# Decoder layer: the arithmetic of the weight units moves from GpSimd to VectorE, and the last pair moves between the output tiles

## What was changed

The ratio, the product and the low half go from GpSimd to VectorE. The ratio reads the transposed weights from PSUM itself, so ScalarE's copy is gone; the second rounding pass (subtracting the rounding constant) becomes part of the product. ScalarE's rounding and high half move to an earlier place in the odd head, ahead of the value copies. GpSimd keeps the gathers and the stores. The transposes of the 17th pair move from ahead of the eight output tiles to between the fourth and the fifth, and VectorE's work for that pair is spread over the fifth to the seventh.

```diff
--- before.py
+++ after.py
@@ -262,9 +262,9 @@
         b_full, a_hi, a_lo = sem("b_full"), sem("a_hi"), sem("a_lo")
         out_full, x_added = sem("out_full"), sem("x_added")
         p_low, value_low = sem("p_low"), sem("value_low")
-        idx_loaded, u_in, u_full, u_copied = sem("idx_loaded"), sem("u_in"), sem("u_full"), sem("u_copied")
+        idx_loaded, u_in, u_full = sem("idx_loaded"), sem("u_in"), sem("u_full")
         u_max, u_scaled, rec_ready, u_ratio = sem("u_max"), sem("u_scaled"), sem("u_rec_ready"), sem("u_ratio")
-        u_round, u_whole, u_quant, u_hi, u_lo = (sem(n) for n in ("u_round", "u_whole", "u_quant", "u_hi", "u_lo"))
+        u_round, u_quant, u_hi, u_lo = (sem(n) for n in ("u_round", "u_quant", "u_hi", "u_lo"))
 
 
         def pj_base(h):
@@ -368,19 +368,7 @@
                         pool.dma_start(scratch[u][r, :], unit16[0:d.n, u].rearrange("p a k -> p (a k)")).then_inc(u_stored, 16)
 
             gather(0)
-            for p, d in enumerate(PAIRS):
-                pool.wait_ge(rec_ready, p + 1)
-                pool.wait_ge(u_copied, p + 1)
-                for u in d.parts:
-                    ins = nc.gpsimd.tensor_tensor(d.columns(unit_w, u), d.columns(unit_w, u), d.spread(u_rec, u), ALU.mult)
-                ins.then_inc(u_ratio, 1)
-                pool.wait_ge(u_whole, p + 1)
-                for u in d.parts:
-                    ins = nc.gpsimd.tensor_tensor(d.columns(unit_w, u), d.columns(unit_w, u), d.spread(u_scale, u), ALU.mult)
-                ins.then_inc(u_quant, 1)
-                pool.wait_ge(u_hi, p + 1)
-                nc.gpsimd.tensor_tensor(unit16[0:d.n, :, 1, 0:d.w], unit_w[0:d.n, :, 0:d.w], unit16[0:d.n, :, 0, 0:d.w],
-                                        ALU.subtract).then_inc(u_lo, 1)
+            for p in range(len(PAIRS)):
                 store(p)
                 if p + 1 < len(PAIRS):
                     gather(p + 1)
@@ -389,19 +377,12 @@
         def _(act):
             def hi_of(dst, src, scale=WS):
                 return nc.scalar.activation(dst, src, ACT.Copy, scale=scale)
-
-            def unit_copy(p):
-                d = PAIRS[p]
-                act.wait_ge(u_max, p + 1)
-                hi_of(unit_w[0:d.n, :, 0:d.w], TBW[0:d.n, :, 0:d.w], 1.0).then_inc(u_copied, 1)
 
             def unit_round(p):
                 d = PAIRS[p]
                 w = unit_w[0:d.n, :, 0:d.w]
                 act.wait_ge(u_ratio, p + 1)
                 nc.scalar.activation(w, w, ACT.Copy, scale=WS, bias=ROUND).then_inc(u_round, 1)
-                act.wait_ge(u_round, p + 1)
-                nc.scalar.activation(w, w, ACT.Copy, scale=1.0, bias=-ROUND).then_inc(u_whole, 1)
 
             def unit_high(p):
                 d = PAIRS[p]
@@ -485,8 +466,6 @@
                         act.wait_ge(lk_roped, n + 1)
                         for c in range(2):
                             take_swapped(base, k + 2 + c, lk_raw, lk_swap, c)
-                    if n % 2:
-                        unit_copy(n // 2)
                     act.wait_ge(shifted, n + 1)
                     nc.scalar.activation(s_sb[:, :, :], s_sb[:, :, :], ACT.Exp, scale=SCALE).then_inc(exp_done, 1)
                     if not (last and h >= HB - 2):
@@ -496,6 +475,9 @@
                     if a == 1 and not (last and g == 1):
                         act.wait_ge(kv_loaded, (it * 2 + g + 2) * 32)
                         hi_of(kv16[:, 0], kv_raw[:, :]).then_inc(kv_hi, 1)
+                    if n % 2:
+                        unit_round(n // 2)
+                        unit_high(n // 2)
                     if more:
                         take(base, k + 4, lv[:, (h + 1) % 2, 0, 0:4, :], 1 / WS)
                     for kind in range(2):
@@ -503,8 +485,6 @@
                         hi_of(pT[:, 0, 4 * kind:4 * kind + 4, :], TB[kind][:, :, :], PS).then_inc(t_free, 1)
                     if more:
                         take(base, k + 5, lv[:, (h + 1) % 2, 0, 4:8, :], 1 / WS)
-                    if n % 2:
-                        unit_round(n // 2)
                     for j in range(4):
                         act.wait_ge(b_full, n * 4 + j + 1)
                         hi_of(head_slots(0, j // 2, g, a, j % 2), pairs(AB[j]), 1 / PS).then_inc(a_hi, 1)
@@ -514,12 +494,9 @@
                         act.wait_ge(o_loaded, (it * 2 + g + 1) * 32)
                         for part in range(2):
                             hi_of(o16[:, 0, part * GROUP:(part + 1) * GROUP], o_raw[:, part]).then_inc(o_hi, 1)
-                    if n % 2:
-                        unit_high(n // 2)
 
             for it in range(ITERS):
                 body(it, it == ITERS - 1)
-            unit_copy(HEADS // 2)
             unit_round(HEADS // 2)
             unit_high(HEADS // 2)
 
@@ -622,6 +599,24 @@
                                         ALU.mult, ALU.max).then_inc(u_scaled, 1)
                 dve.wait_ge(u_scaled, p + 1)
                 nc.vector.reciprocal(u_rec[0:d.n, :, nb], u_scale[0:d.n, :, nb]).then_inc(rec_ready, 1)
+                dve.wait_ge(rec_ready, p + 1)
+                for u in d.parts:
+                    ins = nc.vector.tensor_tensor(d.columns(unit_w, u), d.columns(TBW, u), d.spread(u_rec, u), ALU.mult)
+                ins.then_inc(u_ratio, 1)
+
+            def unit_product(p):
+                d = PAIRS[p]
+                dve.wait_ge(u_round, p + 1)
+                for u in d.parts:
+                    ins = nc.vector.scalar_tensor_tensor(d.columns(unit_w, u), d.columns(unit_w, u), ROUND,
+                                                         d.spread(u_scale, u), ALU.subtract, ALU.mult)
+                ins.then_inc(u_quant, 1)
+
+            def unit_low(p):
+                d = PAIRS[p]
+                dve.wait_ge(u_hi, p + 1)
+                nc.vector.tensor_tensor(unit16[0:d.n, :, 1, 0:d.w], unit_w[0:d.n, :, 0:d.w], unit16[0:d.n, :, 0, 0:d.w],
+                                        ALU.subtract).then_inc(u_lo, 1)
 
             def body(it, first, last):
                 own.enter(PRO, it, D_BODY)
@@ -673,6 +668,8 @@
                     if not (last and h >= HB - 2):
                         dve.wait_ge(wt_hi, n + 3)
                         lo_of(w16[:, h % 2, 1], w_raw[:, h % 2], w16[:, h % 2, 0], WS).then_inc(wt_lo, 1)
+                    if n % 2:
+                        unit_product(n // 2)
                     if more:
                         dve.wait_ge(pj_free, base + k + 4)
                         dve.wait_ge(lk_roped, n + 1)
@@ -696,6 +693,8 @@
                         dve.wait_ge(a_hi, n * 4 + j + 1)
                         lo_of(head_slots(1, j // 2, g, a, j % 2), pairs(AB[j]),
                               head_slots(0, j // 2, g, a, j % 2), 1 / PS).then_inc(a_lo, 1)
+                    if n % 2:
+                        unit_low(n // 2)
                 if last:
                     assert own.n == D_BODY - 6, (own.n, D_BODY)
                 else:
@@ -704,8 +703,13 @@
             for it in range(ITERS):
                 body(it, it == 0, it == ITERS - 1)
             o_low(2 * ITERS - 1)
-            unit_scales(HEADS // 2)
             for t in range(NT):
+                if t == 4:
+                    unit_scales(HEADS // 2)
+                if t == 5:
+                    unit_product(HEADS // 2)
+                if t == 6:
+                    unit_low(HEADS // 2)
                 x_add(t, out_before(ITERS, 0) + t)
 
         @block.tensor
@@ -856,7 +860,7 @@
                         lv_step(base, k + 4, 1 - par, 0)
                     pe.wait_ge(p_ready, n + 1)
                     if n % 2:
-                        pe.wait_ge(u_copied, n // 2 + 1)
+                        pe.wait_ge(u_ratio, n // 2 + 1)
                     for kind in range(2):
                         pe.wait_ge(t_free, it * T_BODY + 2 * h + kind + 1)
                         for j in range(4):
@@ -882,14 +886,16 @@
                                                            start=(i == 0), stop=(i == 2))
                                     if u == NT - 1 and i == 2:
                                         ins.then_inc(b_full, 1)
-                    if n % 2 == 0 or n == HEADS - 1:
-                        unit_transposes((n + 1) // 2)
+                    if n % 2 == 0:
+                        unit_transposes(n // 2)
 
             for it in range(ITERS):
                 body(it, it == 0, it == ITERS - 1)
             pe.wait_ge(a_lo, HEADS * 4)
             pe.wait_ge(o_lo, 4 * ITERS)
             for t in range(NT):
+                if t == NT // 2:
+                    unit_transposes(HEADS // 2)
                 if t >= 2:
                     pe.wait_ge(x_added, out_before(ITERS, 0) + t - 1)
                 out_tile(1, t)
```

## The program it belongs to

```python
x = x + _L0_attn_ref(_layernorm(x), w_q, w_k, w_v, w_o, w_lq, w_lk, w_lv, w_lo)
x = x + _L0_xattn_ref(_layernorm(x), ctx_4096, ctx_4096, Wq, Wk, Wv, Wo, bo, g)
x = x + _L0_ffn_ref(_layernorm(x), w_gate, w_up, w_down, ri_in, ri_mid)

def _L0_attn_ref(x, ...):                 # 32 heads of 128, 8 key heads
    q, k, v = x @ w_q, x @ w_k, x @ w_v
    lq = x @ w_lq
    lk, lv = lq @ w_lk, x @ w_lv
    q, k, lk = rope(q), rope(k), rope(lk)
    return causal(q, k, v) @ w_o + causal(q, lk, lv) @ w_lo

def _int4_block_qdq(w):                   # on w[:, reorder_index], BLK = 16
    wb = w.reshape(out, C // BLK, BLK)
    s = jnp.maximum(jnp.max(jnp.abs(wb), axis=-1, keepdims=True) / 7.0, 1e-08)
    q = jnp.round(jnp.clip(wb / s, -8.0, 7.0)) * s
```

## The kernel as it stood

| | |
|---|---|
| time, median of 3 runs | 1697.48 us (1693.89 to 1703.9) |
| profiled execution, its own time | 1694.64 us |
| its span | 1692.9 us |
| TensorE busy (PE) | 1476.2 us, 87% |
| VectorE busy (DVE) | 1279.1 us, 76% |
| ScalarE busy (ACT) | 837.1 us, 49% |
| GpSimd busy (POOL) | 432.7 us, 26% |

### Its profile

One profiled execution on the slowest core, in us unless ns is written; L12 is line 12 of the kernel. 1 busy time (PEld: TensorE's weight loads), 2 busy tenths in 40 slices (PEclk: granted clock), 3 DMA queues, 4 the chain that ended last, 5 costly groups with the idle time before them and its releaser, 6 DMA issues. The chain is left out here.

```text
span 1692.9 us, 33379 instructions
## 1 busy us (share of the span) xinstructions
PE 1476.2 (87%) x13796; PEld 906.3 (54%) x13796; DVE 1279.1 (76%) x1845; ACT 837.1 (49%) x1348; POOL 432.7 (26%) x325
## 2 busy tenths in 40 slices
PE   5878899999999999999999995768889878998476
PEld 3556557566566566566565662334444444665233
DVE  5687977787787787787787773288999874776996
ACT  3574564554655655656556442067767732221221
POOL 2031340340340340331332234044344200211000
PEclk9998999999999999999999997979999978999689
DMA  5111211211220220220211100110111010000000
GB/s 173 45 35 41 95 44 39 90 51 30 90 67 16 90 67 15 86 64 15 95 49 37 54 23 21 55 31 23 47 45 46 14 67 7 0 0 1 7 19 25
DMA packets 79887, 77.04 MB, mean 46 GB/s; under 512 B 15696, under 2 KB 61520, under 8 KB 79760
## 3 DMA queue, kind: packets, MB, share of 16 engines
q1 hardware_dynamic: 70944, 52.46, 10.3%
q0 software_dynamic: 8672, 22.56, 4.2%
q10 hardware_dynamic: 144, 0.16, 0.0%
HBM read 64.61 MB, written 10.55 MB: 44 GB/s over the span
## 5 line engine op out<-in xcount | busy, mean ns | idle before, releaser
L721 PE MATMUL OB<-o,aT 128*128 128x512 f16 x1536 | 343.7, 385 | 2.1 <-DVE o L531 2.1
L721 PEld LDWEIGHTS OB<-o,aT 128*128 128x128 f16 x1536 | 152.4, 99 | 190.2 <-issue 12.2
L721 PE MATMUL PJ<-w,XT 128*128 128x128 f16 x3072 | 188.6, 223 | 6.2 <-ACT lk_swap L391 6.2
L721 PEld LDWEIGHTS PJ<-w,XT 128*128 128x128 f16 x3072 | 183.4, 100 | 15.6 <-ACT lk_swap L391 8.7
L721 PE MATMUL PJ<-XT,w 128*128 128x512 f16 x768 | 171.5, 379 | 5.0 <-DVE lv L531 4.3
L391 ACT ACTIVATE lv<-PJ 128x512 f16<-128x512 f32 x64 | 38.1, 596 | 276.9 <-PE PJ L721 276.9
L375 POOL TENSOR_TENSOR unit_in<-unit_in,u_rec 128x1024 f32<-128x1024 f32 (+2 forms) x19 | 32.0, 1688 | 452.6 <-ACT unit_in L391 452.6
L721 PEld LDWEIGHTS PJ<-XT,w 128*128 128x128 f16 x768 | 73.4, 98 | 89.5 <-issue 6.1
L1102 POOL TENSOR_TENSOR x_qs<-x_qs,x_qsum 128x1024 f32<-128x1024 f32 x32 | 60.9, 1902 | 140.8 <-DVE x_qsum L1175 140.8
L665 DVE TENSOR_REDUCE k_raw<-s_sb 128x16 f32<-128x1024 f32 x32 | 39.0, 1220 | 75.4 <-ACT s_sb L491 75.4
L1899 PE MATMUL f_YB<-wd_ffn,f_hT 128*128 128x512 f16 (+1 forms) x264 | 68.7, 426 | 21.4 <-DVE f_hT L1789 21.4
(11 more groups left out here) (237 smaller groups left out, 3171.4 us busy)
## 6 DMA issues: line engine op xcount, KB each, us to landing
w_raw<-w_q SPq DMA_DIRECT2D x32, 256.0 KB, 2.7
w_raw<-w_lv SPq DMA_DIRECT2D x32, 256.0 KB, 3.7
o_raw<-w_o SPq DMA_DIRECT2D x8, 1024.0 KB, 5.9
o_raw<-w_lo SPq DMA_DIRECT2D x8, 1024.0 KB, 10.1
scratch<-unit POOLq DMA_DIRECT2D x20, 256.0 KB, 3.0
p_down<-scratch_d SPq DMA_DIRECT2D x4, 688.0 KB, 7.3
X<-x SPq DMA_DIRECT2D x8, 256.0 KB, 5.7
kv_raw<-w_k SPq DMA_DIRECT2D x8, 256.0 KB, 4.3
```

What stands on the lines that cost most here:

```text
L721: last = nc.tensor.matmul(out, lhs(a), rhs(b), start=(n == 0), stop=(n == 3 * len(pairs) - 1))
```

## Forecast, written ahead of the run

It took TensorE as the limit in attention, other engines costing time only where TensorE waits. From 1697 us, less 12 (tail), less 12 (boundaries), plus 2 (added work) gave 1675; it stated 1674 us, range 1662 to 1690.

## On the chip

Faster: a run takes 2.3% less time than it did.

The changed kernel takes 1657.68 us (median of 4 runs, 1656.12 to 1661.5) against 1700.42 us (4 runs, 1693.89 to 1703.9): a ratio of 0.9774, 95% interval 0.975 to 0.9798.

The account below looks back on a forecast made before the run.

Parts of the forecast that it names:

- the tail: End of attention: TensorE's 20.07 us wait for the last gather shrinks to about 8 us, giving 12 us.
- the group boundaries: After every fourth head: TensorE's waits for query copies sum to 18.3 us, of which 12 come back.
- VectorE's new work: Three passes per pair, 3.7 us in every second head, fall largely into idle time; 2 us charged.
- The charge for the early heads: Most of the 2 us charged for VectorE's added passes, as early heads have no output tiles to hide behind.
- GpSimd's arithmetic was off the path: Attention heads: claimed that GpSimd's arithmetic was off the path; no size of its own was given.

## Review

### Why the prediction had the right places and too small a gain

The prediction said that the kernel becomes faster by about 22 us: 12 in the tail, 12 of 18.3 us of waits at the group boundaries, less 2 us for VectorE's new work (1675 us by this sum; it stated 1674). It became faster by 38.7 us in the profiled executions (1692.9 to 1654.2), 4 us outside the range by its runs.

The main cause of the gain: ScalarE no longer rounds the weight unit and makes its high half between a head's attention product and its copies of the next head's queries out of PSUM (the query copies). The seven heads behind a boundary between groups of four, where the split of the output weights stands in the same place, went from 224.2 to 202.3 us, 21.9 us; TensorE's waits for the query copies went from 18.3 to 3.8 us. With rounding and high half put back there and the arithmetic still on VectorE, its product and low half moved behind them, those heads took 14.6 us more than in the changed kernel, others 20.2 us more, and the kernel 1687.93 us. With the high half alone put back, and VectorE's low half behind it, the seven heads took 2.5 us more, so the high half by itself is little of it. The second cause is the tail, 13.7 us.

- **The boundaries: 12 us predicted, 21.9 measured.** This is the step that failed: the prediction took 12 of the 18.3 us of waits as the whole gain and put TensorE's clock at nothing. The waits themselves were a little under-sized: three passes left ScalarE's path there (one rounding pass gone, two passes of 1.05 and 1.07 us moved), against waits of 2.21 and up to 1.01 us in a row. Where the clock was full before, a boundary head gained 1.99 and 1.92 us; six times that is 12. The seventh, head 4, is another case: its query copies had cost 0.31 us, and TensorE waited 2.10 us there for VectorE's low halves of the output weights, slowed to 6.41 us beside GpSimd's low half; both waits are gone. That makes some 14 us of waits, an estimate from these heads. The rest, some 8 us, is TensorE's clock. Behind the waits of one boundary head the kernel before was granted 0.50, the level of 1.2 GHz, from 310 to 315 us and did 13 matrix products; the changed kernel at the same place was granted 1.00, 2.4 GHz, and did 25. The 48 products of two output tiles took 12.89 us there and now 10.53. In five of the seven heads a wait cost its own length and then again what ran slowly behind it.
- **The tail: 12 us predicted, 13.7 measured.** The term was right: TensorE waits 7.85 us for the low halves of the output weights instead of 20.07 us for the gather. With the tail moved alone, this stretch gained 12.8 us. But the gains overlap, which the prediction's sum left out: with the old tail in the changed kernel the gather lands sooner, since the pair before it is done sooner, and the wait is 15.04 us, so that the tail's move is worth only 7.1 us there. With ScalarE's order changed alone the wait was 10.2 us, GpSimd's arithmetic still in place.
- **VectorE's new work: 2 us charged, no net cost.** VectorE is busy for 51.4 us more, yet the odd heads from 5 to 29 take 26.69 us before and after, to 0.02 us. The three passes fell into time that VectorE waited anyway: its idle time ahead of the scores fell from 57.7 to 36.5 us and that ahead of the sum over the exponentials from 75.4 to 51.6, together 45 of the 51.4. The charge for the early heads was right in kind: in heads 1 and 3, without output tiles, the attention product came 7.14 us behind the transposes of the probabilities instead of 6.00, 2.3 us for both. That these two heads still came out even (0.47 us shorter, 0.44 us longer) is luck: TensorE had waited 2.16 us in each behind a VectorE operation that took 2.84 us beside GpSimd's product and now takes 1.22, which the prediction didn't count.
- **"GpSimd's arithmetic was off the path": nearly right for the kernel before, but incomplete.** It held only as long as GpSimd ran beside operations of VectorE that it didn't disturb. In heads 1 and 3 and ahead of head 4 it did: three VectorE steps took 1.6, 1.6 and 1.9 us longer beside it, some 5 us in all, an estimate from these durations. With ScalarE's order changed alone, and GpSimd still doing the arithmetic, the boundary heads gained 29.0 us, but the odd heads lost 47.1, since two of VectorE's operations in each took 3.0 us instead of 1.2 beside GpSimd's, and the kernel took 1709.92 us, slower by a ratio of 1.0076. So the move to VectorE is what makes ScalarE's better order affordable; with ScalarE's rounding and high half at their old places it gained less than the tail alone (1687.93 us, against 1678.5 with the tail moved alone).

What stays open: the start, until the first scores, is 1.4 us shorter in the changed kernel's trace. It lies ahead of all work that the change touches, and the six experiments show 65.0 to 68.5 us there; it is counted as scatter.

### What to carry to other kernels

Where the engine that sets the end shows a short wait, see what the engine named there did in the microseconds before, and move that work to where the same engine idles; then look at the granted clock behind the wait, which can cost as much again. Before moving an operation, see what will run beside it, here on VectorE and GpSimd: an order that gained 29 us in one place lost 47 in another, until the arithmetic left GpSimd. Two changes that shorten the same wait don't add up, so measure each within the other too.

### What the hardware showed

- VectorE operations with two operands in SBUF, started while a GpSimd operation ran, took 2.96 and 3.03 us instead of 1.22 and 1.23, and ended 1.07 to 1.09 us behind it. In all 13 such heads between 200 and 1000 us the two took 2.95 to 3.04 us. One that had started 0.16 us ahead of GpSimd's operation took its usual 1.21 us. In the kernel before, operations with one of two operands in PSUM that started 0.44 us behind GpSimd's product kept their usual time (1.29 us for two).
- Two waits of TensorE of 2.21 and 1.01 us with 0.82 us of work between them were followed by a granted clock of 0.50 for the next 5 us in one boundary head, and by 1.00 in two others with the same waits; a clock that falls in some boundary heads and not in others may also be why executions of the kernel before differ by up to 18 us (1689.05 us at a mean granted clock of 0.947, 1706.96 at 0.936); no run isolates that.
